# Attention written out image by image: probabilities stream past stationary values, shares multiplied in on GpSimd before the transposes, output projection per four images

**Trace summary.** One profiled execution on the slowest core, in us unless ns is written; L12 is line 12 of the kernel. 1 busy time (PEld: TensorE's weight loads), 2 busy tenths in 40 slices (PEclk: granted clock), 3 DMA queues, 4 the chain that ended last, 5 costly groups with the idle time before them and its releaser, 6 DMA issues. The chain is left out here.

```text
span 2632.2 us, 25274 instructions
## 1 busy us (share of the span) xinstructions
PE 1460.9 (56%) x7802; PEld 1182.2 (45%) x7802; DVE 1974.8 (75%) x2269; ACT 1509.9 (57%) x2541; POOL 970.8 (37%) x861
## 2 busy tenths in 40 slices
PE   6898111155254254344344244354678899579993
PEld 4665000144243243233233234243577677468883
DVE  4674899999999999999999999999951476301111
ACT  1232667777777777777777777777752332123431
POOL 1200445545545545545545545545530000221112
PEclk7755555566576576576576575566655655589997
DMA  4001400011011011011011011011111000246662
GB/s 96 1 0 36 147 0 0 0 27 45 0 27 46 0 29 44 0 36 36 0 36 36 0 36 36 1 36 37 33 49 37 1 0 1 105 159 248 252 255 80
DMA packets 51116, 132.38 MB, mean 50 GB/s; under 512 B 8743, under 2 KB 31117, under 8 KB 46670
## 3 DMA queue, kind: packets, MB, share of 16 engines
q1 hardware_dynamic: 33918, 59.06, 8.3%
q0 software_dynamic: 8192, 68.12, 6.8%
q10 hardware_dynamic: 8912, 4.09, 0.6%
HBM read 115.18 MB, written 16.07 MB: 50 GB/s over the span
## 5 line engine op out<-in xcount | busy, mean ns | idle before, releaser
L1003 POOL TENSOR_TENSOR moe_less_by<-moe_pairs 128x384 f32<-128x384 f32 (+11 forms) x648 | 800.9, 1236 | 988.9 <-DVE moe_pairs L1385 799.0
L1378 DVE COPY_PREDICATED moe_pairs<-moe_swap,moe_pairs 128x768 f32<-128x768 int32 (+9 forms) x666 | 821.4, 1236 | 37.6 <-ACT moe_swap L1300 36.5
L1385 DVE COPY_PREDICATED moe_pairs<-moe_swap,moe_held 128x768 f32<-128x768 int32 (+14 forms) x666 | 788.1, 1186 | 22.3
L1298 ACT ACTIVATE moe_held<-moe_pairs 128x768 f32<-128x768 f32 (+16 forms) x648 | 641.9, 991 | 251.3 <-DVE moe_pairs L1385 246.6
L1300 ACT ACTIVATE moe_swap<-moe_less_by 128x384 f32<-128x384 f32 (+11 forms) x648 | 378.4, 584 | 174.3 <-POOL moe_less_by L1003 170.8
L1027 PE MATMUL moe_gate_ps<-early_gate_e,normed 97*128 97x384 f32 (+1 forms) x272 | 193.2, 864 | 474.4 <-ACT moe_picked_t L1217 338.0
L1027 PEld LDWEIGHTS moe_gate_ps<-early_gate_e,normed 97*128 97x128 f32 (+1 forms) x272 | 78.4, 318 | 536.4 <-issue 389.4
L1064 PEld LDWEIGHTS moe_mlp_ps<-moe_picked_t,moe_expert_w 96*96 96x96 f32 x1088 | 212.5, 253 | 48.6 <-issue 37.1
L1064 PE MATMUL moe_mlp_ps<-moe_picked_t,moe_expert_w 96*96 96x128 f32 (+1 forms) x1088 | 223.1, 378 | 7.9 <-DVE moe_product L1329 7.7
L1081 PE MATMUL moe_total_ps<-moe_product,moe_expert_w 96*96 96x128 f32 (+1 forms) x1152 | 178.2, 324 | 75.5 <-DVE moe_product L1329 75.5
L1081 PEld LDWEIGHTS moe_total_ps<-moe_product,moe_expert_w 96*96 96x96 f32 x1152 | 171.3, 211 | 77.3 <-DVE moe_product L1329 77.3
(11 more groups left out here) (229 smaller groups left out, 2080.7 us busy)
## 6 DMA issues: line engine op xcount, KB each, us to landing
ex_w<-in_ex_w POOLq DMA_DIRECT2D x34, 1764.5 KB, 9.9
moe_expert_w<-in_expert_w SPq DMA_DIRECT2D x72, 576.0 KB, 4.3
x_slots<-zeros SPq DMA_DIRECT2D x1, 4992.0 KB, 17.3
y_slots<-zeros SPq DMA_DIRECT2D x1, 4992.0 KB, 33.3
ex_x<-x_slots POOLq DMA_DIRECT2D x34, 96.0 KB, 7.6
y_slots<-ex_y ACTq DMA_DIRECT2D x34, 96.0 KB, 1.7
patches<-in_patches SPq DMA_DIRECT2D x2, 864.0 KB, 9.2
out<-ex_h_rows SPq DMA_DIRECT2D x2, 384.0 KB, 3.0
```

The costliest lines, as they stand in the source:

```text
L1003: nc.gpsimd.tensor_tensor(less_by[g][:, 0:columns(t, stage)[0]], high[:, 0], low[:, 0], ALU.subtract).then_inc(compared, 1)
L1298: nc.scalar.activation(held[g][:, :, 0:moved], low, ACT.Copy).then_inc(marked, 1)
L1378: last = nc.vector.copy_predicated(part_of(low, ks), mask, part_of(high, ks))
L1385: last = nc.vector.copy_predicated(part_of(high_live, ks), mask, part_of(held[g][:, :, 0:moved], ks))
```

**Starting point.**

| what | before |
|---|---|
| time, median of 3 (range) | 2634.79 us (2634.22 to 2636.55) |
| the profiled execution's own time | 2633.86 us |
| its span | 2632.2 us |
| granted TensorE clock, mean of the span | 0.65 |
| 60 to 100 us (projections of L0): PE busy, granted clock | 37.80 of 40 us, 0.99 |
| 140 to 180 us (loop of L0): PE busy, DVE busy, granted clock | 38.16 and 28.00 of 40 us, 0.50 |
| 2140 to 2180 us (loop of L1): PE busy, DVE busy, granted clock | 38.98 and 30.35 of 40 us, 0.51 |
| output projection after the loop of L1 (24 matmuls) | 10.66 us from 2229.90 |
| GpSimd in both loops | no instruction |

**Task.**

```python
# L0: 12 heads of 16
att = jnp.einsum('bhid,bhjd->bhij', q, k) * D ** (-0.5)
att = jnp.where(causal, att, -jnp.inf)
att = jax.nn.softmax(att, axis=-1)
y = jnp.einsum('bhij,bhjd->bhid', att, v)
return y.transpose(0, 2, 1, 3).reshape(B, S, C) @ Wproj
...
# L1: 16 heads of 12
attn_score = jax.nn.softmax(jnp.einsum('bhnd,bhmd->bhnm', q, k) * scale, axis=-1)
g = jax.nn.sigmoid(gating)[None, :, None, None]
attn = (1.0 - g) * attn_score + g * pos_score[None]
attn = attn / jnp.sum(attn, axis=-1, keepdims=True)
y = jnp.einsum('bhnm,bhmd->bhnd', attn, v)
return y.transpose(0, 2, 1, 3).reshape(b, n, d) @ w_proj.T + b_proj
```

**Modification.** The loops are written out image by image. TensorE scores images 0 and 1 ahead; iteration i then waits for the normalized probabilities of image i, transposes them, weighs with the values stationary and the transposed probabilities (68 columns) streaming, and scores image i+2. The result comes out with channels on the partitions, four heads to a bank row at 32 partitions each, so its transposes and the staging buffers go. VectorE's loop is `shift(j)` (maxima and subtraction) and then `sums(j - 1)`. GpSimd multiplies the shares into all probabilities. Keys are spread over the heads by ScalarE, four images at a time. Scores use a ring of four banks. The output projection runs per four images inside the loop, with weights padded to three or four 128-row quads. In L1 the position part is added by four more products with the identity.

```diff
+        k_heads = [sb(f"{name}_kh{u}", [H2, 2, HH, QB * S]) for u in range(2)]
+        probs = [sb(f"{name}_p{u}", [S, heads, S]) for u in range(3)]
+        stat = [sb(f"{name}_st{u}", [S, 4, heads]) for u in range(3)]
         probs_t = [sb(f"{name}_pt{u}", [S, heads, S]) for u in range(2)]
-        y_b = [sb(f"{name}_y{u}", [S, D]) for u in range(2)]
+        pos_v = [sb(f"{name}_pv{u}", [S, heads, ROWS]) for u in range(2)] if gated else []
+        y_all = sb(f"{name}_y_all", [P, QUADS, T])
...
+        s_ps, t_ps, y_ps, out_ps = banks[0:RING], banks[4:6], banks[6], banks[7]
...
+        def bank(j, n):
+
+            return s_ps[(j * BANKS + n) % RING]
...
+            @block.gpsimd
+            def _(pool):
+                for buf in (pos_v if gated else [v_all]):
+                    nc.gpsimd.memset(buf[:, :, :], 0.0).then_inc(cleared, 1)
+                if rope:
...
+                for j in range(BATCH):
+                    pool.wait_ge(inverted if rope else part, j + 1)
+                    nc.gpsimd.tensor_tensor(probs[j % 3][:, :, :], probs[j % 3][:, :, :],
+                                            spread(stat[j % 3][:, 2, :].unsqueeze(2), full),
+                                            ALU.mult).then_inc(normalized, 1)
...
-                def score(b, u):
-                    wait(pe, keyed, b + 1)
-                    wait(pe, shifted, b)
-                    for m, a, e, bank, place in segments:
-                        last = nc.tensor.matmul(s_ps[bank][0:S, place * S:(place + e - a) * S], qk[u][:, m, :],
-                                                k_heads[u][:, m, a:e, :], start=True, stop=True)
-                    last.then_inc(scored, 1)
-
-                def turn(b, u):
-                    wait(pe, exped, b + 1)
-                    for n, (h0, h1) in enumerate(spans):
-                        wait(pe, unturned, b * BANKS + max(0, n - 1))
-                        for h in range(h0, h1):
-                            last = nc.tensor.transpose(t_ps[n % 2][0:S, (h - h0) * S:(h - h0 + 1) * S],
-                                                       probs[u][:, h, :], ident[0:S, 0:S])
-                        last.then_inc(turned, 1)
-
-                def turn_y(b, u):
-                    wait(pe, y_normed, b + 1)
-                    if not isinstance(b, int) or b > 0:
-                        pe.wait_ge(stored, START + b)
-                    for m in range(2):
-                        last = nc.tensor.transpose(turn_y_ps[0:H2, m * S:(m + 1) * S],
-                                                   y_b[u][:, m * H2:(m + 1) * H2], ident[0:S, 0:S])
-                    last.then_inc(y_turned, 1)
-
-                def weigh(b, u):
-                    wait(pe, unturned, (b + 1) * BANKS)
-                    wait(pe, fetched_v, b + 1)
-                    wait(pe, y_normed, b)
-                    for h in range(heads):
-                        last = nc.tensor.matmul(y_ps[0:S, h * hd:(h + 1) * hd], probs_t[u][:, h, :],
-                                                v_b[u][:, h * hd:(h + 1) * hd], start=True, stop=True)
-                    last.then_inc(weighed, 1)
-
-                def step(i, u):
-                    for work, b in ((score, i + 1), (turn, i), (turn_y, i - 1), (weigh, i)):
-                        if there(b):
-                            work(b, u if work in (turn, weigh) else 1 - u)
+                def score(j):
+
+                    pe.wait_ge(keyed, j // QB + 1)
+                    for n in range(BANKS):
+                        use = j * BANKS + n
+                        if use >= RING:
+                            pe.wait_ge(scores_taken, use - RING + 1)
+                        for m, a, e, at, place in segments:
+                            if at == n:
+                                last = nc.tensor.matmul(
+                                    bank(j, n)[0:S, place * S:(place + e - a) * S], qk_all[:, m, j * S:(j + 1) * S],
+                                    k_heads[j // QB % 2][:, m, a:e, j % QB * S:(j % QB + 1) * S], start=True, stop=True)
+                        last.then_inc(scored, 1)
+
+                def turn(j, n):
+
+                    use = j * BANKS + n
+                    if use >= 2:
+                        pe.wait_ge(unturned, use - 1)
+                    for h in range(*spans[n]):
+                        last = nc.tensor.transpose(t_ps[use % 2][0:S, (h - spans[n][0]) * S:(h - spans[n][0] + 1) * S],
+                                                   probs[j % 3][:, h, :], ident[0:S, 0:S])
+                    last.then_inc(turned, 1)
+
+                def weigh(j, n):
+
+                    if n == 0:
+                        if j:
+                            pe.wait_ge(y_taken, j)
+                        if gated:
+                            pe.wait_ge(pos_scaled, j + 1)
+                            for q in range(QUADS):
+                                nc.tensor.matmul(y_ps[:, q * S:(q + 1) * S],
+                                                 pos_v[j % 2][:, 4 * q:4 * q + 4, :].rearrange("p h e -> p (h e)"),
+                                                 ident[0:S, 0:S], start=(q == 0), stop=False)
+                    pe.wait_ge(unturned, j * BANKS + n + 1)
+                    for h in range(*spans[n]):
+                        q, row = h // 4, h % 4 * ROWS
+                        rows = hd if gated else ROWS
+                        last = nc.tensor.matmul(y_ps[row:row + rows, q * S:(q + 1) * S],
+                                                v_all[:, j, h * rows:(h + 1) * rows], probs_t[j % 2][:, h, :],
+                                                start=(h < 4 and not gated), stop=(h >= heads - 4))
+                    if n == BANKS - 1:
+                        last.then_inc(weighed, 1)
+
+                def out(q, m):
+
+                    pe.wait_ge(y_taken, QB * (q + 1))
+                    if q or m:
+                        pe.wait_ge(out_added, 2 * q + m)
+                    for c in range(QUADS):
+                        last = nc.tensor.matmul(out_ps[0:H2, 0:QB * S], w_proj[:, c, m * H2:(m + 1) * H2],
+                                                y_all[:, c, q * QB * S:(q + 1) * QB * S], start=(c == 0),
+                                                stop=(c == QUADS - 1))
+                    last.then_inc(out_made, 1)
...
-                pipeline(pe, step)
-
-                pe.wait_ge(stored, START + BATCH)
-                for n in range(NCH):
+                score(0)
+                score(1)
+                for i in range(BATCH):
+                    pe.wait_ge(normalized, i + 1)
+                    turn(i, 0)
+                    turn(i, 1)
+                    weigh(i, 0)
+                    if BANKS == 3:
+                        turn(i, 2)
+                    for n in range(1, BANKS):
+                        weigh(i, n)
+                    if i + 2 < BATCH:
+                        score(i + 2)
                     for m in range(2):
-                        k = 2 * n + m
-                        if k >= 2:
-                            pe.wait_ge(out_added, k - 1)
-                        cols = min(T, (n + 1) * CH) - n * CH
-                        for c in range(2):
-                            last = nc.tensor.matmul(s_ps[k % 2][0:H2, 0:cols], w_proj[:, c, m * H2:(m + 1) * H2],
-                                                    y_all[0:H2, c, n * CH:n * CH + cols], start=(c == 0), stop=(c == 1))
-                        last.then_inc(out_made, 1)
+                        if i >= QB and (i - m) % QB == 0:
+                            out(i // QB - 1, m)
+                for m in range(2):
+                    out(NB - 1, m)
...
+                def keys(n, first, end):
+
+                    if first == 0:
+                        act.wait_ge(projections_taken, 4 * n + 4)
+                        if n >= 2:
+                            act.wait_ge(scored, (n - 1) * QB * BANKS)
+                    for x in range(first, end):
+                        m, h = divmod(x, HH)
+                        last = nc.scalar.activation(k_heads[n % 2][:, m, h, :],
+                                                    qk_all[:, 2 + m, n * QB * S:(n + 1) * QB * S],
+                                                    ACT.Copy, scale=head_mask[:, h:h + 1])
+                    if end == heads:
+                        last.then_inc(keyed, 1)
...
+                def take_y(j):
+                    act.wait_ge(weighed, j + 1)
+                    nc.scalar.activation(y_all[:, :, j * S:(j + 1) * S],
+                                         y_ps[:, 0:QUADS * S].rearrange("p (q s) -> p q s", s=S),
+                                         ACT.Copy).then_inc(y_taken, 1)
+
+                def exponentials(j):
+                    if gated:
+                        act.wait_ge(scores_taken, (j + 1) * BANKS)
+                    else:
+                        act.wait_ge(shifted, j + 1)
```

(193 more changed lines are left out.)

38 lines of the change are left out of this document (13 added, 25 removed).

**Forecast.** TensorE at half clock was taken to set the pace in both attention loops; added waits gave +87 us in L0 and +126 in L1, +213, shaded to +200: likeliest 2835 us, 8 in 10 between 2745 and 2870.

**Effect.** Slower: a run takes 5.0% more time than it did.

The changed kernel takes 2762.28 us (2761.20 to 2764.15) against 2634.51 us for the kernel before beside it: ratio 1.0496, 95% interval 1.0482 to 1.0509, 128 us slower. The profiled execution has a span of 2762.5 us, 130.3 us over the one before.

The account below looks back on a forecast made before the run.

Parts of the forecast that it names:

- What bounds the kernel in the loops: Both attention loops: TensorE sets the pace at half clock, 7.67 us an image in L0 and 9.95 in L1.
- The parts named for L0: TensorE's image in L0: scores about 2.7 us, transposes 1.4, the output's own transposes 0.4, weighing 2.7.
- The chain of waits: Both loops: scores, shift, sums, GpSimd and transposes follow one another, adding a wait of about 6.4 us in L0, 7.6 in L1.
- The price of the weighing: Weighing in both loops: as many products, each streaming 68 columns where it loaded 68, so priced the same, 2.7 us in L0.
- The count of periods: Both loops: the longer period counts some 15.5 times each, giving +87 us in L0 and +126 in L1.
- a clock that may rise: Whole kernel: the clock may rise at times, so the sum of +213 us is shaded to +200.
- What was said to cancel: Ends of the attention loops: the shorter tail and the keys spread ahead roughly cancel.
- The way to the other side: Both loops: doubled clock and overlapping products end periods near 7.6 and 9.9 us, about 2625 us; faster by over 0.2%: 4%.

**Why the direction was right and the size too large.**

**The main cause.** The changed kernel is slower because VectorE takes the maxima of image j before the sums of image j-1. The scores of j are issued directly ahead of the transposes of j-1, and these now need the sums and the normalization of j-1. So scores, mask, maxima, subtraction, sums, GpSimd and transposes stand in one line for every image, and TensorE waits up to 5.54 us an image in L0 and 6.69 in L1 (less where the projection of four images falls into the wait). Exchanging the two calls in VectorE's loop and nothing else brought the time from 2762.3 to 2644.7 us, and so gave back 118 of the 128 us lost.

**What bounds the kernel in the loops** was right: the prediction let TensorE set the pace in both. It was busy 38.2 and 39.0 of 40 us at granted clocks of 0.50 and 0.51, with periods of 7.67 and 9.95 us, so any wait put into its list would show. The parts named for L0 add up to 7.2 us of the 7.67; the scores took 2.76 and not 2.7, and 0.37 us of waiting for ScalarE was left out.

**The chain of waits** was right, link by link, and a little too long. The prediction had TensorE wait in every image for one line of work: mask, maxima, subtraction, sums, reciprocal and GpSimd's multiplication, with nothing overlapping but the output projection. For L0 the forecast was 6.4 us of waiting (6.4 and 6.8 of TensorE's work make 13.2 us, where it wrote 13.3); measured were 5.75, from the end of the scores, where the projection's products begin (170.85), to the next transposes (176.60). For L1 it was 7.6; measured 6.9, from 3.69 us after the start of the scores at 2231.48 (a following projection starts that far behind them, 2219.30 against 2215.61) to 2242.07. GpSimd's pass was scaled from another of its operations, 1.82 us for 768 elements, and put at 1.9 and 2.5 us; it took 1.55 and 2.06.

**The price of the weighing is the step that missed most.** The prediction kept it as it was, 2.7 us in L0 (and so 3.65 in L1, from 2147.96 to the scores at 2151.61), since a product streams 68 columns where it had loaded 68:

```profile
2147.96 3.80 PE L594 MATMUL a_ps<-a_v,a_pt 68*68 68x12 f32 x32 [0.26 <-ACT a_pt L656]
```

It took 1.12 and about 1.5 us. Two things lie in this. Results of neighbouring heads go to different groups of 32 partitions: with heads of the same group made neighbours and the products unchanged, 24 matmuls took 1.48 us and not 1.12 in L0, and 32 took 2.29 and not 1.48 in L1. That this is overlap is the reading that fits. And in L0 the greater part, from 2.68 to 1.48 us, came without that overlap, with values of 32 columns stationary in place of probabilities of 68; what exactly gives it was not isolated. The Trainium skill, TensorE: Matmul & The Clock Gate, Part 3 (packing small matmuls), says that products whose outputs lie on different 32-partition slices run at the same time, and gives 2.38 times for three of them with 512 columns. This case agrees in kind; the size here, with 68 columns, was 1.48 to 1.12 us, 1.3 times, in L0, and 2.29 to 1.48 us, 1.5 times, in L1.

**The count of periods** was taken as 15.5 and should have been 14: the last two images follow each other without the wait (their transposes begin at 265.87 and 268.33 us), since no later image's maxima stand before their sums. With measured periods the sum is 14 x (11.22 - 7.67) = 50 us in L0 and 14 x (15.83 - 9.95) = 82 in L1, 132 in all, against 213 in the forecast (which then took 13 off for a clock that may rise). Of the gap of 81 us, 1.5 x 9.4 = 14 us are the count. TensorE's part came out shorter by 1.25 and 1.55 us a period, 15.5 x 2.8 = 43 us: the weighing by 1.6 and 2.15 (58 us), less 0.35 and 0.6 that the rest took over its price. The shorter waits are 15.5 x (0.65 + 0.7) = 21 us. The last 3 us lie in periods that were a little shorter on average than the two read here.

**What was said to cancel**, the keys spread ahead of the loops against the shorter tail, nearly did. The first transposes came 2.8 us later in L0 and, counted from the norm's start, 11.8 in L1; from the transposes of the 15th image to the next norm it was 9.2 and 6.0 us shorter. At the entry of L1 the keys that ScalarE spreads ahead of taking the position products held TensorE up, 5.4 us in one wait:

```profile
PE a_ps L628 <- ACT a_v_all L714: 5.4, 1, 5.4
```

**The way to the other side**, a doubled clock and overlapping products bringing the periods down to the old ones, was half real. The products became cheap, in part by what reads as overlap, and the granted clock rose from 0.50 and 0.51 to 0.59 and 0.54 in the windows of the loops. But the waiting was on VectorE and GpSimd, which neither shortens.

**What the chain hid.** GpSimd's multiplication over all probabilities looks like the price of the change: cut to one head it gave back 52 us. With VectorE's order mended the same cut gave 1 us. And a second order of the same kind stood behind the first: ScalarE does the exponentials of image i+1, and spreads keys, before it evicts the transposes of image i, which held TensorE up for 38 us in L0 and 18 in L1 once VectorE was mended. With the exponentials put behind the evictions as well the kernel took 2615.7 us, 0.6% under the kernel before. That edit gave 34.7 us in L0 and cost 5.1 in L1, where with the later exponentials GpSimd's pass stood on TensorE's path again (30.1 us of waits for it in the loop of L1).

So with both orders changed L0 is 30.8 us shorter than before, part of it at a higher granted clock. L1 is longer in either order. With VectorE's order alone mended it took 7.6 us more than before: its first transposes came 11.9 us later, 14 periods took 2.8 us more (10.03 us each against a mean of 9.83), and the stretch from there to the next norm was 7.1 us shorter. So what the new dataflow then costs in L1 lies mainly at its entry, ahead of the first transposes. VectorE's order is what made the changed kernel slower; ScalarE's hid a further 29 us.

**What to carry to other kernels.**

When a step is moved ahead of another engine's work (here normalization ahead of the transposes), write out for one period which image each engine works on and look for an instruction of the next image standing in front of one that this image waits for; two images in flight become one, here with three buffers for the probabilities. Cutting an operation on such a chain tells its length and not its cost: mend the order first, then cut again. Look at each loop by itself, as the second change of order helped L0 and hurt L1. And weigh streamed against stationary by the rows of similar shapes, not by the column count alone.

**What was not expected of the hardware.**

- A float32 matmul with 12 or 32 stationary and 68 moving columns took 47 to 72 ns at half clock. With 68 stationary columns one took 112 ns with 16 moving (the weighing of L0 before the change), and a transpose with 68 moving took 114 ns. One with 128 stationary and 68 moving took about 230 ns.
- The granted clock went up where TensorE did less. In the loop of L0 it was 0.50 with 38.2 of 40 us busy before, 0.59 with 24.6 after, and 0.80 with 30.5 when both orders were mended, where transposes took 0.90 us for 12 instead of 1.57. These are readings of three kernels; no run isolated what raised it.
- VectorE's sum of one image began 0.07 us before the subtraction of the next image had ended in the records (173.67 against 172.74 + 1.00), while the subtraction, which needs the maxima, began 0.03 us behind them (172.74 against 171.71 + 1.00). The two that came closer together touch different buffers; that this is the reason was not tested.
